# Spare bf16 products of ones in two key-column attentions of an eight-core kernel

**Profiler page.** How to read it: one execution, slowest core, us unless ns; L and a number is a source line. 1 busy time by engine, 2 the same in 40 slices (tenths; PEclk the granted TensorE clock), 3 DMA queues, 4 the chain that set the end, 5 groups by cost and what they waited for, 6 DMA issues and landing times. The chain is left out here.

```text
span 3195.3 us, 45526 instructions; the slowest of 8 cores (3176.8 to 3195.3 us)
## 1 busy us (share of the span) xinstructions
PE 2530.2 (79%) x13768; PEld 1646.8 (52%) x13768; DVE 1955.9 (61%) x5451; ACT 1756.1 (55%) x4270; POOL 870.5 (27%) x847
## 2 busy tenths in 40 slices
PE   4898588865994333899999999978548898989896
PEld 1223366651223222366666666656327777777775
DVE  3884577744633997377777777622335666666664
ACT  1686376732551223377777777622226777777773
POOL 4110554411000688000000000000036455555550
PEclk6899799975765566599999999989659999999997
DMA  5110100002000122111101101010020000000000
GB/s 97 19 8 1 65 1 1 1 3 80 2 1 17 53 79 79 42 29 29 28 15 29 29 22 28 1 53 4 14 79 2 27 28 15 21 15 28 8 1 4
DMA packets 73755, 84.87 MB, mean 27 GB/s; under 512 B 8525, under 2 KB 59642, under 8 KB 72314
## 3 DMA queue, kind: packets, MB, share of 16 engines
q1 hardware_dynamic: 70666, 76.71, 9.6%
q10 hardware_dynamic: 2592, 4.72, 0.4%
q0 software_dynamic: 256, 0.52, 0.1%
HBM read 56.71 MB, written 25.10 MB: 26 GB/s over the span
## 5 line engine op out<-in xcount | busy, mean ns | idle before, releaser
L580 PE MATMUL l2a_att_ps<-l2a_att_kT,l2a_att_qT 68*128 68x512 f32 (+3 forms) x1536 | 578.8, 517 | 17.3 <-DMA l2a_att_kT<-l2a_k_node 17.3
L580 PEld LDWEIGHTS l2a_att_ps<-l2a_att_kT,l2a_att_qT 68*128 68x128 f32 x1536 | 274.8, 199 | 231.5 <-issue 201.4
L654 ACT ACTIVATE l2a_att_other<-l2a_att_ps 128x512 f32<-128x512 f32 (+3 forms) x384 | 184.4, 489 | 242.5 <-PE l2a_att_ps L580 242.5
L715 DVE TENSOR_TENSOR l2a_att_s<-l2a_att_ps,l2a_att_other 128x512 f32<-128x512 f32 (+3 forms) x384 | 208.5, 555 | 154.4 <-ACT l2a_att_other L654 150.7
L720 DVE CUSTOM_DVE_ANT_0 l2a_att_s<-l2a_att_s,mask 128x128 f32<-128x128 f32 (+7 forms) x256 | 194.2, 759 | 34.1 <-issue 0.5
L550 POOL COPY l2a_att_weight<-l2a_weight 128x16 f32<-128x16 f32 x16 | 10.6, 664 | 690.3 <-PE l2a_att_ps L611 690.1
L643 ACT ACTIVATE l2a_att_s<-l2a_att_s,l2a_att_least 128x128 f32<-128x128 f32 (+7 forms) x256 | 197.4, 771 | 0.0
L1287 DVE CUSTOM_DVE_ANT_0 l3f_layers_s<-l3f_layers_ps,l3f_layers_mask 128x160 f32<-128x160 f32 x384 | 109.0, 321 | 142.8 <-PE l3f_layers_ps L1129 136.4
L1797 DVE CUSTOM_DVE_ANT_0 l0a_att_dump<-l0a_att_ps,l0a_att_bias 128x1024 f32<-128x1024 f32 x128 | 153.3, 1218 | 29.0 <-PE l0a_att_ps L1642 24.2
L1249 ACT ACTIVATE l3f_layers_s<-l3f_layers_s,l3f_layers_low 128x160 f32<-128x160 f32 x384 | 160.1, 418 | 15.1 <-DVE l3f_layers_low L1287 13.6
L1150 PE MATMUL l3f_layers_ps<-l3f_layers_v,l3f_layers_pT 128*128 128x64 f32 x768 | 141.6, 266 | 31.8 <-ACT l3f_layers_pT L1263 30.5
(11 more groups left out here) (569 smaller groups left out, 6428.3 us busy)
## 6 DMA issues: line engine op xcount, KB each, us to landing
l3f_layers_wqkv<-in_L_ffn_Wqkv SPq DMA_DIRECT2D x6, 1536.0 KB
l2a_q<-l2a_route_q_stage SPq DMA_DIRECT2D x8, 1024.0 KB
l2a_k<-l2a_route_k_stage SPq DMA_DIRECT2D x8, 1024.0 KB, 5.3
l2a_att_qT<-l2a_q SPq DMA_DIRECT2D x16, 512.0 KB
l2a_att_kT<-l2a_k SPq DMA_DIRECT2D x16, 512.0 KB
l2f_w<-in_L_ffn_W SPq DMA_DIRECT2D x2, 2048.0 KB
l3f_layers_wo<-in_L_ffn_Wo SPq DMA_DIRECT2D x6, 512.0 KB, 3.6
l0a_att_bias<-l0a_vec SPq DMA_DIRECT2D x16, 128.5 KB
```

What stands on the lines that cost most here:

```text
L580: mm = pe.matmul(banks[:, c, 0:w], qT[b][0:K, at:at + P], kT[b][0:K, c * L + k0:c * L + k0 + w], start=True, stop=True)
L654: act.activation(other[:, use % 2, 0:w], unit_banks(use)[:, 1, 0:w], ACT.Copy).then_inc(other_ready, 1)
L715: dve.tensor_tensor(x[:, k0:k0 + w], banks[:, 0, 0:w], other[:, use % 2, 0:w], ALU.min).then_inc(unit_read, 1)
```

**Timings so far.**

| what | us |
|---|---|
| time, median of 3 runs | 3307.47 (3214.82 to 3371.4) |
| profiled execution, its own time | 3197.21 |
| its span, slowest core | 3195.3 |
| TensorE (PE) busy | 2530.2 (79%) |
| TensorE weight loads (PEld) busy | 1646.8 (52%) |
| VectorE (DVE) busy | 1955.9 (61%) |
| ScalarE (ACT) busy | 1756.1 (55%) |
| GpSimd (POOL) busy | 870.5 (27%) |

**Computes.**

```python
q, k, v = (split_heads(x @ w) for w in (wq, wk, wv))      # 16 heads x 1024 x 8
scores = q @ k.T / sqrt(8) (+ rel_bias, or a causal mask)  # 1024 x 1024 a head
out = softmax(scores) @ v                                  # then @ wo
x = layernorm(x + out)
```

**Patch.** A bf16 tile of ones of 128 x 512 is made, and a helper multiplies it by the bf16 identity into a bank that the next product overwrites. The helper is called ahead of each of the first 24 units, in both attentions, and, in the causal one, ahead of the first and the third column of each step. TensorE's wait for the constants moves ahead of the first units.

```diff
--- before.py
+++ after.py
@@ -1491,7 +1491,7 @@
         pT = [sb(f"pT{b}", [P, Q4, BANK]) for b in range(PT)]
         U, turned = sb("U", [P, 2, BANK]), sb("turned", [P, 2, BANK])
         inv = sb("inv", [P, 2, PER, Q4])
-        ident_b = sb("ident_b", [P, P], BF16)
+        ident_b, ones_b = sb("ident_b", [P, P], BF16), sb("ones_b", [P, BANK], BF16)
         if bias_rows is not None:
             bias = [sb(f"bias{b}", [P, BIAS_COLS]) for b in range(BIASES * Q4)]
             far = sb("far", [P, heads])
@@ -1630,6 +1630,10 @@
                 if was == "out":
                     pe.wait_ge(turned_copied, y + 1)
 
+            def spare(bank):
+
+                pe.matmul(ps[:, bank, :], ident_b[:], ones_b[:], start=True, stop=True)
+
             def unit(u):
 
                 H, qt, hh = units[u]
@@ -1638,6 +1642,8 @@
                 pe.wait_ge(qk_ready[b], 64)
                 if u >= 2:
                     pe.wait_ge(lows, u - 1)
+                if u < ahead:
+                    spare(2 * (u % 2))
                 for j in range(0, m, BANK):
                     mm = pe.matmul(ps[:, 2 * (u % 2) + j // BANK, 0:min(BANK, m - j)], qT[b][rows_of, qt * P:(qt + 1) * P], kT[b][rows_of, j:min(j + BANK, m)], start=True, stop=True)
                     if j + BANK < m:
@@ -1653,6 +1659,8 @@
                 if n == first_step[H]:
                     pe.wait_ge(rows_in, 16 * Q4 * (H + 1))
                 ring_free("column", (n, hh))
+                if causal and column_order(n).index(hh) % 2 == 0:
+                    spare(ring_bank("column", (n, hh)))
                 out, diagonal = ps[:, ring_bank("column", (n, hh)), :], causal and kt // PER == hf
                 nb, ne = near_cols(n)
                 mm = pe.matmul(out[:, a:BANK], kT[b][rows_of, kt * P:(kt + 1) * P], qT[b][rows_of, hf * BANK + a:(hf + 1) * BANK], start=True,
@@ -1694,10 +1702,10 @@
                     mm = pe.transpose(ps[:, ring_bank("out", H), j * P:(j + 1) * P], U[:, H % 2, j * P:(j + 1) * P], S.ident[:])
                 mm.then_inc(u_turned, 1)
 
+            pe.wait_ge(consts, 1)
             for u in range(ahead):
                 for _ in unit(u):
                     pass
-            pe.wait_ge(consts, 1)
             for H in rows_at[-1]:
                 turn_rows(H)
             for n in range(len(steps) + TAIL):
@@ -1779,6 +1787,7 @@
                     dve.memset(bias[b][:, FAR + NEAR:BIAS_COLS], 0.0)
             dve.memset(ps[:, 7, :], 0.0)
             dve.tensor_copy(ident_b[:], S.ident[:])
+            dve.memset(ones_b[:], 1.0)
             if causal:
                 dve.tensor_scalar(after[:], S.mask[:, L - P:L], -1.0, BIG, ALU.mult, ALU.add)
                 dve.drain()
```

**Predicted.** TensorE was taken to bound the second attention below full clock; 6 us saved there less 2 us for leading spares gave about 4 us saved, likeliest 3303 or 3193 us by level. Predicted 3290 us, range 3175 to 3350.

**After the run.** The edit cost 1.0% of the run time.

The changed kernel takes 3237.91 us (median of 20 runs, 3212.5 to 3386.53), the kernel before 3204.25 us in as many; the ratio is 1.0104, with a 95% interval of 1.0084 to 1.0124, so about 33 us slower. (The median of 3307.47 us told of before came from three runs, in two of which one die had a lower clock and ran longer; the ratio is of runs without that.) The profiled execution has a span of 3224.7 us against 3195.3, on core 7 against core 4.

What follows compares the result with a forecast made beforehand.

Steps and rivals of the forecast that it cites:

- the memset and the moved wait: Before the first units: the memset and the earlier wait on the constants hide behind the operand loads.
- 117 us at full clock: Second attention, 780 to 940 us: its TensorE work at full clock, 160 x 0.73.
- 26 us of spares: Second attention: 96 spares, 2 in each of 48 steps, add 26 us of full-clock work, making 143 us.
- a clock of 0.93: Second attention: granted clock expected to rise from 0.73 to 0.93, short of 1.00 because exponentials still stop TensorE.
- my sum: Second attention: full-clock work with spares divided by the clock, 143 / 0.93 = 154 us against 160, 6 us saved.
- The price of a spare: Second attention: a 512-column spare costs about 0.54 us at half clock, 0.27 at full, from the timeline's product times.
- The leading spares: 24 ahead of first units: mostly hidden by VectorE's 1218 ns in the first attention; 2 us lost in the second.
- The level: Whole kernel: median put nearer 3307 us, the median before, than the profiled execution's 3197 us.
- the small gain that the sum gave: Whole kernel: all terms together save about 4 us on an execution of 3197 us, inside the noise.
- Its strongest adverse case: Second attention: clock stays at 0.73, 96 spares take 36 us, the leading ones 2 more; time 3345 us.

Runs made afterwards that it cites:

- the column spares alone: Changed kernel without the spares ahead of the first units, keeping 96 ahead of two columns a step of the causal attention; ratio 1.0133 against the kernel before.
- the leading spares alone: Changed kernel without the 96 spares ahead of columns, keeping the 24 ahead of the first units of both attentions; ratio 1.0064 against the kernel before.
- the spares ahead of units: Changed kernel with 96 causal-attention spares moved ahead of units between the columns, none ahead of the first units; ratio 1.0055 against the kernel before.

**Why the prediction was wrong.**

**The main cause.** The change makes the kernel 33 us slower (ratio 1.0104) because its spare products are work for an engine that sets the pace, and the faster clock that they bring gives back only part of it. In the causal attention's columns 96 spares take the stretch from 177.4 to 189.4 us on the mean core, while the granted clock rises from 0.74 to 0.88. With the column spares alone, one core had the same 96 spares at a clock of 0.75 and took 214 us; so they cost about 37 us at the old clock, and the faster clock gave back about 25 of them. With no spare there the stretch is 177.1 us, with 192 it is 224.9. Another 14 us are the two stretches of first units, where nothing is gained at all. That makes 26 us on the mean core and 29.8 on the two slowest ones, which the metric compares.

**What was right.** I said that TensorE bounds the second attention and runs below full speed, and it does; the clock answers to the spares; the memset and the moved wait are free (with the column spares alone the leads were 37.4 and 26.0 us against 37.6 and 25.8). That a change of this kind stays within 2% was right too.

**The step that failed: the time was divided by the clock.** I turned the stage into 117 us at full clock, added 26 us of spares, and divided by a clock of 0.93, as if twice the clock halved the time. It doesn't, even where TensorE is never idle. The causal attention is a fixed list of steps of four columns, and some steps ran at half clock on one core and at full clock on another. These are four of the last, the same 65 products on core 4 and on core 3 of the kernel before (each line has the stretch, its length, busy time and count of TensorE, its weight loads and VectorE, ScalarE and GpSimd; the third figure from the end is the granted clock):

```profile
935.51:951.99 16.48, 16.48 (x65) 3.82 (x65) 0.00 (x0) 7.80 (x18) 0.00 (x0) 0.50 0.01 1
...
920.33:930.43 10.10, 10.10 (x65) 3.48 (x64) 0.00 (x0) 7.17 (x18) 0.00 (x0) 1.00 0.01 2
...
```

The factor is 1.63, with TensorE busy all along. Four early steps, where it also waits at full clock, give 14.99 and 10.42 us, a factor of 1.44:

```profile
788.22:803.21 14.99, 14.88 (x72) 4.03 (x71) 6.30 (x28) 8.28 (x18) 0.00 (x0) 0.50 0.00 0
...
780.58:791.00 10.42, 9.26 (x71) 3.31 (x70) 5.78 (x27) 8.28 (x19) 0.00 (x0) 1.00 0.00 0
...
```

Over the 22 steps that were seen at both levels in the two kernels without column spares (each step timed from its first product with the values to that of the next) it is 87.4 us against 57.6, a factor of 1.52. The test of the step is the four cores that had 0.92, nearly the clock of the forecast: my sum, set up for the whole stretch, gives (131.9 + 26) / 0.93 = 170 us for them, and they took 182. These 12 us are the largest miss in the stretch; 7 more come from the lower clock of the other cores, and outside of it the first units cost 14 us where I had 2.

**The price of a spare** was about right: I took 0.54 us at half clock and 0.27 at full. The four last steps above, with 8 spares in them and at full clock, take 12.26 us on core 1 of the changed kernel, 0.27 us a spare more:

```profile
944.98:957.24 12.26, 12.26 (x73) 3.94 (x73) 0.00 (x0) 7.34 (x18) 0.00 (x0) 1.00 0.01 2
...
```

Over all steps that can be compared it is 0.26 us at full clock and 0.60 at half. (The work figure would give 33.7 / 96 = 0.35 us, but part of that rise is the old products, whose time fell by less than the clock rose.) A single spare's start-to-start time doesn't halve either. At half clock it is 0.54 us; at full clock, core 0 of the changed kernel has 0.32 us from the start of a spare to that of the column behind it:

```profile
902.34 0.39 PE L1635 MATMUL l1a_att_ps<-l1a_att_ones_b,l1a_att_ident_b 128*128 128x512 bf16 x1
902.66 0.23 PE L1666 MATMUL l1a_att_ps<-l1a_att_qT,l1a_att_kT 50*128 50x128 bf16 x1
...
```

The Trainium skill, page "TensorE: Matmul & The Clock Gate", Part 1, measures 215.7 ns start to start for 512 columns at full clock, back to back. The 0.32 us here, between products of different weights, are longer than that.

**The clock that I expected was too high and too even.** I forecast 0.93 everywhere. The mean was 0.88: 0.92 on four cores, 0.82 to 0.85 on the other four. That makes the mean stretch 189 us where the cores at 0.92 had 182. But a better clock would not have saved the forecast: even at 0.92 the stretch is 5 us longer than the mean before. The clock was lost in spells that being busy didn't prevent: on core 7 it was 0.57 over 42 us in which TensorE was busy for 41.85. The same page of the Trainium skill says, in the same part, that the throttled state is the default and that activity releases it. The rise from 0.74 to 0.88 agrees; the 42 us at 0.57 do not, if a busy engine is activity. With the spares cut to 128 columns the clock did not move (0.74), and with 192 full ones it was 0.87, no more than with 96. What begins and ends a spell at half clock stays open.

**The leading spares were not hidden.** I said that VectorE's 1218 ns for a unit hide two products and most of a spare. But two half-clock products and a spare take 0.98 + 0.52 = 1.50 us (my own 0.54 us a product would have given 1.62), and TensorE had only the 1.22 us, so each of the 24 units of the first attention lost about 0.26 us, 6.3 us where I had none. In the causal attention, where short units leave still less room, it was 7.8 us where I had 2. With the leading spares alone the kernel was slower by 0.64%, and the columns behind them no faster (177.1 us). In the first attention they had nothing to win: VectorE set the pace there, at 1.15 to 1.28 us a unit, and a faster TensorE would only have waited longer.

**The level was luck.** I put the time at 3290 us, near the median of 3307 us that three runs of before gave; over 20 runs that median is 3204 us, and the profiled execution at 3197 us had been the better guide. The range, up to 3350, did hold the 3237.91 us; the small gain that the sum gave was the wrong side. Its strongest adverse case, 38 us slower, has the size of the outcome but not its way: it let the clock stay at 0.73, and the clock rose.

**What to carry to other kernels.**

Where an engine is already busy 96% of a stretch, filler work for the sake of its clock is paid for in full and gives back less than the clock ratio promises. Before adding it, look for the same instructions at both clocks, on two cores or in two steps, and take the gain from there (1.4 to 1.6 here, not 2). Read granted clock and length stage by stage and core by core: the busy share said 96% and 97% for 177 and 189 us. Compare cores of like clock with each other to get the price of the filler alone, since clock times length moves with the clock. Filler placed behind the wait that paces a stage costs what it overruns the partner's slack by (1.50 us against 1.22).

**What the runs showed of the hardware.**

Twice the granted clock shortened the same 65 products, run without a gap, from 16.48 to 10.10 us, by a factor of 1.63. The clock can stay at half (0.50) through 70 us in which TensorE is busy without a gap, as on one core with the spares ahead of units; and the same program has it at 0.92 on core 1 and 0.83 on core 0, in one execution. Spares of 128 columns left the clock at 0.74; as many of 512 columns brought it to 0.88; twice as many of those did no better, 0.87. So neither the busy share nor the number of products in these rows tells the clock, and more filler doesn't make it steady.
